# Float16 operands for the up-projection of two feed-forward stages, and another order of two tile loads

### Which function is being tuned?

```python
def _L0_ffn_ref(x, w1, s1, w2, s2, w3, s3):
    def dequant_q40(w, s, out_features, in_features):
        msb = w >> 4
        lsb = (w & 15 ^ 8) - 8
        g = jnp.concatenate([msb, lsb], axis=1).reshape(-1, GROUP)
        deq = g.astype(s.dtype) * s[:, None]
        return deq.reshape(out_features, in_features)
    ...
    W1 = dequant_q40(w1, s1, hidden, dim)      # hidden 1376, dim 512
    W3 = dequant_q40(w3, s3, hidden, dim)
    W2 = dequant_q40(w2, s2, dim, hidden)
    a = jnp.einsum('bsd,hd->bsh', x, W1)
    b = jnp.einsum('bsd,hd->bsh', x, W3)
    h = jax.nn.silu(a) * b
    return jnp.einsum('bsh,dh->bsd', h, W2)

x = L0_attn_hidden_states
x = x + 0.5 * _L0_ffn_ref(_layernorm(x), w1, s1, w2, s2, w3, s3)
x = x + _L0_attn_ref(_layernorm(x), ...)       # q, k, v projections by signs of the weights
x = x + 0.5 * _L0_ffn_ref(_layernorm(x), w1, s1, w2, s2, w3, s3)
```

### What was edited?

The up matrices and the normalised, transposed rows are kept as a high and a low part in float16 instead of float32r. To fit float16, the scales of each weight row are multiplied in `weight_prep` by a power of two that depends on the largest scale of that row, and the rows by 2^11 through `rstd`. The factors are taken out again by a per-partition scale in the `Silu` of the first matrix and in the product with the second, which becomes a `scalar_tensor_tensor`. All scales of the up matrices are now loaded by four DMAs into one tile ahead of the packed weights, and VectorE works out the factors in a chain of small instructions before GpSimd begins. In `ffn_project` the load of the next tile's rows is issued ahead of that of the residual tile. The hunks left out repeat these edits in `ffn_project` and in the calls of `rstd_on_pool`.

```diff
--- before.py
+++ after.py
@@ -27,6 +27,11 @@
 SUB = TT // P
 LN_EPS = 1e-5
 FIN_LIMIT = 1e6
+XGAIN = 2.0 ** 11
+WGAIN = 2.0 ** 11
+EXPONENT = 0x7F800000
+TWICE_BIAS = float(254 << 23)
+SCALE_FLOOR = 2.0 ** -100
 
 
 FREE = 16
...
@@ -105,7 +110,7 @@
     chain.link(g.tensor_tensor(tmp[:, :], rstd[:, :], rstd[:, :], ALU.mult))
     chain.add(g.tensor_tensor(tmp[:, :], tmp[:, :], ve[:, :], ALU.mult))
     chain.wait_apart()
-    chain.link(g.tensor_scalar(tmp[:, :], tmp[:, :], -0.5, 1.5, ALU.mult, ALU.add))
+    chain.link(g.tensor_scalar(tmp[:, :], tmp[:, :], -0.5 * gain, 1.5 * gain, ALU.mult, ALU.add))
     g.tensor_tensor(rstd[:, :], rstd[:, :], tmp[:, :], ALU.mult).then_inc(rstd_ready, 1)
 
 
@@ -124,7 +129,8 @@
         sign_bank, down_bank = bank[0:BANKS], bank[BANKS:]
         ident = W["ident"]
         packed = [sb(f"packed_up{i}", [P, DC, GROUP], I32) for i in range(RING)]
-        gscale = [sb(f"gscale_up{i}", [P, DC, 2], F32) for i in range(RING)]
+        gscale = sb("gscale_up", [P, 2, HC, 2 * DC], F32)
+        gmax, gfit = sb("gscale_max", [P, 2 * HC], F32), sb("gscale_fit", [P, 2 * HC], F32)
         nib = [sb(f"nib{i}", [P, DC, 2, GROUP], I32) for i in range(RING)]
         PR = HID * 4 // (2 * GROUP)
         packed2 = sb("packed2", [P, PR, GROUP], I32)
...
@@ -198,8 +205,13 @@
                 if before is None or before > 0:
                     sp.wait_ge(deq_ready, u - RING + 1 + FREE)
                 sp.dma_start(packed[slot][0:n].rearrange("p k c -> p (k c)"), w_view[w][rows, :]).then_inc(packed_ready[slot], 16)
-                sp.dma_start(gscale[slot][0:n].rearrange("p k h -> p (k h)"), s_view[w][rows, :]).then_inc(packed_ready[slot], 16)
-
+
+            sp.wait_ge(gtail_set, 1)
+            with nc.allow_non_contiguous_dma("eight scales per row"):
+                for w in range(2):
+                    sp.dma_start(gscale[:, w, 0:HC - 1, :], s_view[w][0:(HC - 1) * P, :].rearrange("(c p) g -> p c g", p=P)
+                                 ).then_inc(gscale_loaded, 16)
+                    sp.dma_start(gscale[0:HTAIL, w, HC - 1, :], s_view[w][(HC - 1) * P:HID, :]).then_inc(gscale_loaded, 16)
             for v in range(RING):
                 load(v, v // 2, v % 2, v, 0)
             with sp.Fori(0, LOOPS) as i:
@@ -236,18 +248,22 @@
         def _(pool):
             def scale(u, ch, slot):
                 n, _ = rows_of(ch)
+                at = slice(slot % 2, slot % 2 + 1)
+                row = gscale[0:n, at, ch if isinstance(ch, int) else bass.ds(ch, 1), :]
                 pool.wait_ge(nib_float, u + 1)
                 pair = nib[slot][0:n].rearrange("p k h c -> p (k h) c").bitcast(F32)
                 nc.gpsimd.tensor_tensor(pair,
-                                        gscale[slot][0:n].rearrange("p k h -> p (k h)").unsqueeze(2).to_broadcast([n, 2 * DC, GROUP]),
+                                        (row if isinstance(ch, int) else row.rearrange("p w c g -> p (w c) g")).rearrange("p c g -> p (c g)").unsqueeze(2).to_broadcast([n, 2 * DC, GROUP]),
                                         pair, ALU.mult).then_inc(deq_ready, 1)
 
             pool.sem_inc(deq_ready, FREE)
+            nc.gpsimd.memset(gscale[:, :, HC - 1, :], 1.0).then_inc(gtail_set, 1)
             nc.gpsimd.memset(ident[:, :], 0.0).then_inc(ident_zero, 1)
             pool.wait_ge(ident_zero, 1)
             nc.gpsimd.affine_select(out=ident[:, :], in_=ident[:, :], compare_op=ALU.not_equal, fill=1.0, base=0,
                                     pattern=[[-1, P]], channel_multiplier=1).then_inc(ident_ready, 1)
             nc.gpsimd.memset(W["neg_half"][:, :], -0.5)
+            pool.wait_ge(gscale_ready, 1)
             with pool.Fori(0, LOOPS) as i:
                 for v in range(RING):
                     scale(i * RING + v, i * 2 + v // 2, v)
...
@@ -266,7 +282,7 @@
             def unpack(u, ch, slot, uses):
 
                 n, _ = rows_of(ch)
-                dve.wait_ge(packed_ready[slot], 32 * uses)
+                dve.wait_ge(packed_ready[slot], 16 * uses)
                 dve.wait_ge(deq_turned, u - RING + 1 + FREE)
                 nc.vector.tensor_scalar(nib[slot][0:n, :, 0, :], packed[slot][0:n], 4, None, ALU.arith_shift_right)
                 nc.vector.tensor_scalar(nib[slot][0:n, :, 1, :], packed[slot][0:n], 28, 28, ALU.arith_shift_left,
@@ -276,12 +292,25 @@
                 n, cols = rows_of(ch)
                 dve.wait_ge(hi_done, u + 1)
                 nc.vector.tensor_tensor(W["up_lo"][w][:, :, cols], bank[slot][:, :, 0:n],
-                                        W["up_hi"][w][:, :, cols].bitcast(F32), ALU.subtract).then_inc(lo_done, 1)
+                                        W["up_hi"][w][:, :, cols], ALU.subtract).then_inc(lo_done, 1)
 
             AHEAD = 3
             dve.sem_inc(lo_done, FREE)
             for u in range(AHEAD):
                 unpack(u, u // 2, u, 1)
+
+
+            dve.wait_ge(gscale_loaded, 64)
+            rows_g = gscale.rearrange("p w c g -> p (w c) g")
+            chain_fit = Chain(dve, gscale_fitted)
+            chain_fit.link(nc.vector.tensor_reduce(gmax[:, :], rows_g, AX.X, ALU.max, apply_absolute_value=True))
+            chain_fit.link(nc.vector.tensor_scalar(gmax[:, :], gmax[:, :], SCALE_FLOOR, None, ALU.max))
+            chain_fit.link(nc.vector.tensor_scalar(gmax.bitcast(I32)[:, :], gmax.bitcast(I32)[:, :], EXPONENT, None, ALU.bitwise_and))
+            chain_fit.link(nc.vector.tensor_scalar(gfit.bitcast(I32)[:, :], gmax.bitcast(I32)[:, :], -1.0, TWICE_BIAS, ALU.mult, ALU.add))
+            chain_fit.link(nc.vector.tensor_scalar(gfit[:, :], gfit[:, :], WGAIN, None, ALU.mult))
+            nc.vector.tensor_scalar(W["up_scale"].rearrange("p w c -> p (w c)"), gmax[:, :], 1.0 / (WGAIN * XGAIN), None, ALU.mult)
+            nc.vector.tensor_tensor(rows_g, rows_g, gfit[:, :].unsqueeze(2).to_broadcast([P, 2 * HC, 2 * DC]),
+                                    ALU.mult).then_inc(gscale_ready, 1)
             with dve.Fori(0, LOOPS) as i:
                 for v in range(RING):
                     a = v + AHEAD
@@ -443,7 +472,7 @@
         turn_bank = [up_bank[1][0], up_bank[1][1], up_bank[0][0], up_bank[1][0]]
         xin = W["xin"]
         xres = sb("xres", [P, SUB, D], F32)
-        xT_hi, xT_lo = sb("xT_hi", [P, DC, TT], F32R), sb("xT_lo", [P, DC, TT], F32R)
+        xT_hi, xT_lo = sb("xT_hi", [P, DC, TT], F16), sb("xT_lo", [P, DC, TT], F16)
         sil, h = sb("sil", [P, TT], F32), sb("h", [P, TT], F32)
         h_hi = [sb(f"h_hi{i}", [P, TT], F32R) for i in range(2)]
         h_lo = [sb(f"h_lo{i}", [P, TT], F32R) for i in range(2)]
...
@@ -516,7 +545,7 @@
                     dve.wait_ge(xT_hi_done, SUB * t + s + 1)
                     nc.vector.tensor_tensor(xT_lo[:, :, s * P:(s + 1) * P],
                                             turn_bank[s][:, :].rearrange("p (k n) -> p k n", k=DC),
-                                            xT_hi[:, :, s * P:(s + 1) * P].bitcast(F32), ALU.subtract).then_inc(xT_lo_done, 1)
+                                            xT_hi[:, :, s * P:(s + 1) * P], ALU.subtract).then_inc(xT_lo_done, 1)
 
             def main(t, has_next):
                 for m in range(HC):
@@ -524,7 +553,8 @@
                     dve.wait_ge(a_read, c0 + 1)
                     dve.wait_ge(hi_done, c0 + FREE)
                     dve.wait_ge(lo_done, c0 + FREE)
-                    nc.vector.tensor_tensor(h[0:n], sil[0:n], up_bank[m % 2][1][0:n, :], ALU.mult).then_inc(b_read, 1)
+                    nc.vector.scalar_tensor_tensor(h[0:n], up_bank[m % 2][1][0:n, :], W["up_scale"][0:n, 1, m:m + 1], sil[0:n],
+                                                   ALU.mult, ALU.mult).then_inc(b_read, 1)
                     dve.wait_ge(hi_done, c0 + 1 + FREE)
                     nc.vector.tensor_tensor(h_lo[m % 2][0:n], h[0:n], h_hi[m % 2][0:n].bitcast(F32),
                                             ALU.subtract).then_inc(lo_done, 1)
@@ -560,7 +590,8 @@
                     n, c0 = rows(m), t * HC + m
                     act.wait_ge(up_ready, c0 + 1)
                     act.wait_ge(b_read, c0 + FREE)
-                    nc.scalar.activation(sil[0:n], up_bank[m % 2][0][0:n, :], ACT.Silu).then_inc(a_read, 1)
+                    nc.scalar.activation(sil[0:n], up_bank[m % 2][0][0:n, :], ACT.Silu,
+                                         scale=W["up_scale"][0:n, 0, m:m + 1]).then_inc(a_read, 1)
                     act.wait_ge(b_read, c0 + 1 + FREE)
                     act.wait_ge(down_done, t * HC + max(m - 1, 0) + FREE)
                     nc.scalar.copy(h_hi[m % 2][0:n], h[0:n]).then_inc(hi_done, 1)
...
@@ -728,8 +759,8 @@
             load_in(1)
             store(0)
             with sp.Fori(0, NT - 2) as z:
+                load_in(z + 2)
                 residual(z + 1)
-                load_in(z + 2)
                 store_parts(z)
                 store(z + 1)
             residual(LAST)
...
@@ -1671,8 +1704,9 @@
```

(18 more changed lines are left out.)

### What does the profiler show before the change?

One profiled execution on the slowest core, in us unless ns is written; L12 is line 12 of the kernel. 1 busy time (PEld: TensorE's weight loads), 2 busy tenths in 40 slices (PEclk: granted clock), 3 DMA queues, 4 the chain that ended last, 5 costly groups with the idle time before them and its releaser, 6 DMA issues. The chain is left out here.

```text
span 1847.0 us, 26284 instructions
## 1 busy us (share of the span) xinstructions
PE 1666.6 (90%) x8188; PEld 940.2 (51%) x8268; DVE 1057.7 (57%) x1439; ACT 804.4 (44%) x1443; POOL 171.3 (9%) x184
## 2 busy tenths in 40 slices
PE   4499999999963899999999999999976599999998
PEld 3377778677730133333333333333325388888886
DVE  8621444434335788888888888888818622222212
ACT  5511122222211377777777777777761111111111
POOL 6000121111213000000000000000006400000000
PEclk9899999999975799999999999999988799999999
DMA  4200111111112011111111011111024400101010
GB/s 135 93 24 1 69 35 43 62 37 55 46 37 89 1 32 31 30 31 30 30 30 30 25 30 30 30 30 30 7 88 139 150 1 23 45 23 46 13 33 23
DMA packets 84658, 80.23 MB, mean 43 GB/s; under 512 B 31936, under 2 KB 62848, under 8 KB 84224
## 3 DMA queue, kind: packets, MB, share of 16 engines
q1 hardware_dynamic: 84608, 79.57, 13.8%
HBM read 51.35 MB, written 27.79 MB: 43 GB/s over the span
## 5 line engine op out<-in xcount | busy, mean ns | idle before, releaser
L1243 DVE TENSOR_REDUCE at_negmax<-at_max 128x1 f32<-128x1024 f32 x512 | 608.0, 1215 | 132.7 <-PE at_max L1360 125.8
L1325 ACT ACTIVATE at_prob<-at_s 128x512 f32<-128x512 f32 x990 | 538.3, 596 | 190.9 <-PE at_s L1390 187.4
L1360 PE MATMUL at_max<-at_kst,at_qst 96*128 96x512 bf16 x1024 | 275.9, 390 | 32.3 <-DMA at_qst<-qparts 25.1
L1390 PE MATMUL at_s<-at_qst,at_kst 128*128 128x512 bf16 x913 | 289.4, 386 | 9.9 <-issue 5.3
L1400 PE MATMUL at_o<-at_prob,at_vst 128*32 128x512 f32 x2048 | 273.9, 607 | 6.5 <-issue 2.9
L1390 PEld LDWEIGHTS at_s<-at_qst,at_kst 128*128 128x128 bf16 x990 | 77.0, 97 | 309.8 <-ACT at_prob L1325 279.6
L1360 PEld LDWEIGHTS at_max<-at_kst,at_qst 96*128 96x128 bf16 x1024 | 98.2, 98 | 168.2 <-DVE at_negmax L1243 43.3
L527 DVE TENSOR_TENSOR ffn_h<-ffn_sil,ffn_up 128x512 f32<-128x512 f32 (+1 forms) x44 | 30.3, 688 | 243.4 <-ACT ffn_sil L563 243.4
L1036 PE MATMUL f_up<-f_xT_hi,up_hi 128*128 128x512 f32 (+1 forms) x352 | 144.3, 410 | 1.4 <-DVE f_xT_lo L809 1.4
L1036 PE MATMUL f_up<-f_xT_lo,up_hi 128*128 128x512 f32 (+1 forms) x352 | 140.1, 398 | 0.0
L594 PE MATMUL ffn_up<-ffn_xT_hi,up_hi 128*128 128x512 f32 (+1 forms) x352 | 138.4, 393 | 1.4 <-DVE ffn_xT_lo L517 1.4
(11 more groups left out here) (162 smaller groups left out, 2072.5 us busy)
## 6 DMA issues: line engine op xcount, KB each, us to landing
at_qst<-qparts SPq DMA_DIRECT2D x192, 64.0 KB, 2.2
qparts<-f_parts SPq DMA_DIRECT2D x16, 384.0 KB, 2.6
xin<-in_x SPq DMA_DIRECT2D x4, 1024.0 KB, 7.1
f_xres<-in_x SPq DMA_DIRECT2D x4, 1024.0 KB, 5.3
x<-f_xres SPq DMA_DIRECT2D x4, 1024.0 KB, 4.5
attn_out<-at_out SPq DMA_DIRECT2D x16, 256.0 KB, 2.6
op_res<-x SPq DMA_DIRECT2D x16, 256.0 KB, 2.8
x<-op_res SPq DMA_DIRECT2D x16, 256.0 KB, 2.0
```

Of the source, the lines that this page charges most:

```text
L1243: nc.vector.tensor_reduce(negmax[half][:, col:col + 1], max_bank[j % 2][:, :], AX.X, ALU.max, negate=True).then_inc(max_read, 1)
L1325: nc.scalar.activation(prob[n % 2][:, h, :], bank_of(s, wide), ACT.Exp).then_inc(exp_done, 1)
L1360: last = nc.tensor.matmul(max_bank[j % 2][:, half * TT:(half + 1) * TT], qst[i][0:SROWS, t // SUB, h, t % SUB * P:(t % SUB + 1) * P], kst[ ...
L1390: nc.tensor.matmul(bank_of(s, wide), kst[i][:, kt * P:(kt + 1) * P], qst[i][:, half, h, :], start=True, stop=True).then_inc(s_ready, 1)
```

### How fast was the old version?

| | us |
|---|---|
| median of 3 runs | 1852.28 (1848.41 to 1854.25) |
| profiled execution, its own time | 1848.8 |
| its span in the profile | 1847.0 |
| TensorE busy | 1666.6 (90% of the span) |
| VectorE busy | 1057.7 (57%) |
| ScalarE busy | 804.4 (44%) |
| GpSimd busy | 171.3 (9%) |

### Faster or slower?

Faster: a run takes 2.3% less time than it did.

The changed kernel takes 1806.79 us (median of 4 runs, 1805.15 to 1813.00) against 1850.91 us before (median of 4, 1848.41 to 1854.25). The ratio is 0.9773, 95% interval 0.9748 to 0.9797: faster by 44 us. The profiled execution took 1805.44 us, its span 1803.7 us.

The account below looks back on a forecast made before the run. The prediction took TensorE's gapless matmuls, each costing its pitch, to bound both feed-forward stages where the change acts. Its sum was 1852 - 31 - 8 + 3 = 1816 us, 1805 to 1830 in 8 of 10 cases.

Parts of the forecast that it names:

- Float16: Both feed-forward stages: 2112 up-projection matmuls move from the float32r to the float16 pitch, 15 ns each, about 31 us less.
- The rival, a loss at the switch between types: Preparation starts some 25 us late, float16 gain lost at switches to float32r: about 1865 us; held unlikely, slower 0.04.
- The earlier load: Projection: TensorE waits twice for its operand's low parts, 8.3 us in all; sending xin's load first returns about 8 us.
- The weight preparation: Before the first feed-forward: front-loaded scales start it 8 us later, fewer loop loads win perhaps 5 us: +3 us.
- The scalings in the existing instructions: The new scalings ride in instructions that exist already; the forecast sum gives them no term.

### Why the prediction held, and where its sum was off

The forecast was 1816 us, from 1852: 31 us less by float16, 8 less by the earlier load, 3 more for the weight preparation. The kernel took 1806.8 us against 1850.9, so 44 us were gained where 36 were forecast. The main cause is the one that was named first: 2112 up-projection matmuls, one after another without a gap, each start 216 ns apart in float16 where they started 231 ns apart in float32r. Float16 alone, with the loads in their old order, took the kernel from 1851.8 to 1819.9 us. Most of the missing 8 us lie in the earlier load, which the forecast counted too low by about 6.

**Float16: right, and rightly sized.** The prediction read the pitch of float16 from matmuls of the same shape that the kernel already had, in the fused projection, and multiplied the difference by 2112. Its two readings, 216 and 232 ns, are 16 ns apart, which would be 34 us; it took 15 ns, which is 31.7 us, and wrote 31. In the trace after, 48 up matmuls went from 11.11 to 10.38 us in the second feed-forward, 0.73 us in each of 44 such blocks, or 32 us. The timed run of float16 alone gave -31.9 us (interval -27 to -34). That run has the longer weight preparation and slightly longer waits in it, some 5 us, so the pitch by itself would be a few us larger there; the interval is too wide to tell. That was possible because two things were read from the trace and not assumed: TensorE had no gaps there, so its pitch was the stage's pace, and the listed duration of a matmul (393 ns in the second feed-forward before), most of which overlaps with its neighbour, is not its cost. The Trainium skill (TensorE: Matmul & The Clock Gate, "Wait — 56ns, not 53.3ns?") gives 215.7 ns between the starts of 512-column matmuls at 2.4 GHz; this trace agrees for float16, with 216 ns.

**The rival, a loss at the switch between types: rightly held unlikely.** The prediction's way to about 1865 us was that the preparation starts some 25 us late and that the gain of float16 is lost wherever TensorE goes over to float32r. The preparation's first multiply came 4.7 us later. From the last float16 matmul of a chunk to the third float32r one 0.68 us pass, which is 216 + 231 + 231 ns, the sum of the three pitches.

**The earlier load: the mechanism was right, its size was not.** The prediction counted the time that TensorE stood waiting for the projection's low parts, 8.3 us in two tiles, and expected about 8 back. The order of the loads changed alone gave 14.5 us (interval 11 to 18), of which 6.9 and 6.6 lie in tiles 1 and 2 of the first feed-forward, where the waits had been. The step that was too small is that only the waited time was counted. The missing part is TensorE's clock. After the wait of 4.33 us the granted clock was 0.50, the 1.2 GHz level, for the next 5 us: the twelve or so matmuls behind the wait started about 427 ns apart instead of 216 or 231, which is another 2.5 us, and the same behind the other wait of 3.96 us. With the late load kept and TensorE given 16 matmuls to do during the wait, whose results nobody uses, the clock stayed at 1.00 and the two tiles became 2.1 and 2.6 us shorter, though VectorE still waited 20.0 us for the rows. The slow clock could have been read before: the timeline before lists the projection's matmuls at 0.63 us behind the wait and at 0.38 twelve us later. The clock row of the page does not show it, because one of its slices is 46 us wide. The Trainium skill (TensorE: Matmul & The Clock Gate, "What's actually happening") describes a clock that is halved when the engine has been idle and given back when it works again; the 0.50 and 1.00 of these runs agree.

**The weight preparation: right in sum by luck, wrong in both of its terms.** The prediction set 8 us of later start, because all scales are loaded ahead of the first weights, against 5 us won in the loop that then has half as many loads; together +3. The stage became 3.8 us longer. The start was later by 4.7 us, not 8. The prediction took the price of a DMA packet, 35 ns, times the number of rows. What the trace shows is the queue: SyncE issues the four loads of scales first, and the first load of packed weights goes out at 3.27 us instead of 0.73 (before, then after, where one row sums up fourteen issues):

```profile
0.73 0.39 SPq L200 DMA_DIRECT2D packed_up<-in_w  x1
```

```profile
3.27 20.73 SPq L207 DMA_DIRECT2D packed_up<-in_w  x14
```

So the first unpacking moves by 2.5 us, from 3.05 to 5.54; the four loads themselves land in 2.2 to 2.4 us each. The chain of seven small VectorE instructions takes another 1.6 us, from 6.86 to 8.50, and the rest lies between its end and GpSimd's first multiply at 8.94. The loop won nothing: GpSimd's pairs of multiplies come 3.25 us apart before the change (13.57 to 16.83) and 3.25 us apart after it (18.13 to 24.63 for two), though SyncE had half as many loads to issue; the loads were not what set that loop's pace. The 0.9 us between the 4.7 and the stage's 3.8 were won elsewhere in the stage, where it was not followed up. With the scales loaded unit by unit again and the chain left out, the first feed-forward began at 86.99 us instead of 91.53. In the time of the whole kernel that did not show clear of the scatter (1805.9 against 1806.8 us).

**The scalings in the existing instructions: not free, but off the path.** The `Silu` with a per-partition scale takes 688 ns where the one without took 598, the product with the scale 750 instead of 688. Nothing waited for them: TensorE had no gap in these chunks.

### What carries over to other kernels?

Where TensorE runs without gaps, take the distance between the starts of neighbouring matmuls of either type from the trace and multiply the difference by the count: here 15 ns by 2112 gave a forecast of 31 us, and the pitches after the change add up to 32. Where TensorE waits, look at the granted clock behind the wait as well as at the wait: a wait of 4.3 us cost 6.9 here, and of the 13.5 us that two tiles gained by another order of loads some 5 lay behind the waits. What lies behind a wait is no fixed price: it was 2.5 us twice in the kernel before, and 3.0 and 1.3 with float16 and the old order. A queue that issues in order should not hold a load that is free to go behind one that has to wait: two lines exchanged gave 14.5 us by themselves.

### What did the runs show of the hardware that was not expected?

Float32r costs more than float16 only at the full clock. At a granted clock of 1.00 matmuls of 512 columns start 231 ns apart in float32r and 216 in float16; at 0.50 it is 425 to 430 ns in float32r (230.12 to 230.98 us for two, behind the first wait before the change) and 428 in float16. Nor do the weight loads, 188 ns in float32r and 98 in float16, set the float32r pitch: in the last chunk, with 96 weight columns, a load takes 161 ns and the pitch is still 230 ns. These are TensorE's weight loads and matmuls at the end of the kernel before (start us, us, instruction):

```profile
1834.07 0.16 PEld L594 LDWEIGHTS ffn_up<-ffn_xT_hi,up_hi 128*96 128x96 f32 x1
...
1835.44 0.19 PEld L607 LDWEIGHTS ffn_y<-down_hi,ffn_h_hi 128*128 128x128 f32 x1
```

```profile
1834.06 0.39 PE L594 MATMUL ffn_up<-ffn_xT_hi,up_lo 128*96 128x512 f32 x1
...
1835.21 0.39 PE L594 MATMUL ffn_up<-ffn_xT_lo,up_hi 128*96 128x512 f32 x1
```

Between the two matmuls lie five pitches, 1.15 us. What does set the 231 ns was not tried and stays open.

How long the clock stays low behind a wait is not given by the wait. In the last tile of the first feed-forward TensorE stands idle for 10.49 us and soon after for 1.40 us, in the kernel before and in the changed one alike. Before, seven matmuls behind the 1.40 us ran slow; after, none did (before, then after):

```profile
535.74 0.61 PE L1014 MATMUL f_x<-f_zT_hi,qkv_sign 128*128 128x512 f16 x1 [1.40 <-DVE f_zT_lo L815]
```

```profile
508.77 0.39 PE L1047 MATMUL f_x<-f_zT_hi,qkv_sign 128*128 128x512 f16 x1 [1.40 <-DVE f_zT_lo L846]
```

Over all the runs the number of slow matmuls at this place goes from none to fourteen, which is 0 to 3 us. The stretch from there to attention is short where it is none (54.6 to 55.2 us: the changed kernel, float16 with the old order, the sixteen extra matmuls) and long where it is more (56.6 to 57.1 us: the kernel before, the order alone, the scales unit by unit). So a difference of some 2 us in that stretch says nothing about an edit elsewhere. What decides it was not tried and stays open.
